# Attention + FFN sandwich: the mix of the next part placed behind W1 and W2 and done in rounded products, two normalizations moved to other engines, the relative bias loaded by GpSimd's queue

### What does this kernel compute?

```python
def attn(x, ln_g, ln_b, W_h, b_h, W_qk, b_qk, os_gamma, os_beta, rel_emb, W_out, b_out):
    normed = layernorm(x, ln_g, ln_b)
    hid = silu(normed @ W_h + b_h);  v, gate = hid[..., :256], hid[..., 256:]
    qk = silu(normed @ W_qk + b_qk)
    quad_q, lin_q, quad_k, lin_k = heads(qk[..., None, :] * os_gamma + os_beta)
    # groups of G = 32 tokens, rows of n = 256 tokens
    sim = einsum('bgid,bgjd->bgij', quad_q, quad_k) / G + rel_pos_bias(rel_emb, G, 128 ** 0.5)
    quad_out = einsum('bgij,bgje->bgie', relu(sim) ** 2, v)
    lin_out = einsum('bde,bgnd->bgne', einsum('bgnd,bgne->bde', lin_k, v) / n, lin_q)
    return (gate * (quad_out + lin_out)) @ W_out + b_out + x

def ffn(x):                        # ternary weights, one scale per output
    h = silu(lin(x, w1)) * lin(x, w2)          # 128 -> 512
    h = gelu(lin(h, h1));  h = gelu(lin(h, h2))   # 512 -> 512
    return lin(h, w3)                           # 512 -> 128

x = x + layernorm(attn(layernorm(x), ...))     # x: 16 x 256 x 128, float32
x = x + layernorm(ffn(layernorm(x), ...))
```

### Which lines change?

1. `mix`: v and the weights are split in high and low halves, and each float32 product becomes three float32r products (high by high, high by low, low by high). ScalarE applies the activation of v a second time for its high half and rounds the weights, VectorE makes their low halves, GpSimd that of v.
2. The loop is turned: W1 and W2 of chunk i stand at the end of the step, ahead of `mix(i + 1)`; the transpose of x1 stands ahead of the similarities; the output projection stands in the middle of H1. VectorE's and ScalarE's work on W1/W2 moves with it.
3. z is normalized on ScalarE, with a mean prepared by GpSimd; x is normalized (the copy for the residual) on GpSimd.
4. The relative bias is spread by GpSimd's queue, ahead of the rounding loads of the FFN weights, which now come after the roots of chunks 0 and 1. ScalarE makes the bias row ahead of the rounding of the attention weights, and the 9 products that only keep TensorE busy become 5, and 3 behind the product of the bias.

```diff
# TensorE
             def mix(i, blocks=range(KH)):
-                pe.wait_ge(v_set, 2 * i + 2)
-                pe.wait_ge(other_set, i + 1)
+                pe.wait_ge(other_lo_set, i + 1)
                 for k in blocks:
                     pe.wait_ge(gate_set, KH * i + k + 1)
                     for r in range(ROWS):
-                        pe.wait_ge(same_set, ROWS * i + r + 1)
+                        pe.wait_ge(same_lo_set, ROWS * i + r + 1)
+                        if k == 0:
+                            pe.wait_ge(v_lo_set, 2 * i + r + 1)
                         for t in range(2):
-                            last = pe.matmul(ps, v_tok[...], weights[...], start=(t == 0), stop=(t == 1))
+                            pe.matmul(ps, hi, by_hi, start=(t == 0), stop=False)
+                            pe.matmul(ps, hi, by_lo, start=False, stop=False)
+                            last = pe.matmul(ps, lo, by_hi, start=False, stop=(t == 1))
                     last.then_inc(mix_ps, 1)
...
             keep_busy(WARM_UP[0])        # 9 -> 5
             (rel_bias product)
+            keep_busy(WARM_UP[1])        # 3
...
             def steps(with_lo):
+                def gated_whole(f):
+                    pe.wait_ge(x1t_hi_set, f + 1)
+                    pe.wait_ge(x1t_lo_set, f + 1)
+                    pe.wait_ge(other_lo_set, f + 2)
+                    gated_layer(f, with_lo)
                 def ffn_and_attention(i, ahead):
                     f = i - 1
-                    pe.wait_ge(x1t_hi_set, f + 1)
-                    pe.wait_ge(x1t_lo_set, f + 1)
-                    gated_layer(f, with_lo)
+                    first_hidden_layer(f, with_lo, WHOLE, range(2))
                     project_out(i)
-                    first_hidden_layer(f, with_lo, WHOLE, range(2))
+                    first_hidden_layer(f, with_lo, WHOLE, range(2, KF))
                     if ahead:
                         turn_x_hat(i + 1)
-                    first_hidden_layer(f, with_lo, WHOLE, range(2, KF))
+                    second_hidden_layer(f, with_lo, WHOLE, range(2))
                     if ahead:
                         project_gate(i + 1, [0])
-                    second_hidden_layer(f, with_lo, WHOLE, range(KF - 1))
+                    second_hidden_layer(f, with_lo, WHOLE, [2])
                     if not ahead:
                         turn_x1_hat(i)
                     second_hidden_layer(f, with_lo, WHOLE, [KF - 1])
...
                         turn_z(f, range(TILES), B_TOK)
+                        turn_x1_hat(i)
                         similarities(i + 1)
                         linear_scores(i + 1)
                         project_gate(i + 1, [1])
-                        turn_x1_hat(i)
+                        gated_whole(i)
                         mix(i + 1)
+                gated_whole(0)
                 with pe.Fori(1, CHUNKS - 1) as i:
# ScalarE
             def activations_v(i, halves=range(2)):
+                    act.activation(v_hi[...], bank[B_V[n]][:, :], ACT.Silu)
                     act.activation(v_tok[...], bank[B_V[n]][:, :], ACT.Silu).then_inc(v_set, 1)
+            def round_same_tile(i):
+                for r in range(ROWS):
+                    act.wait_ge(same_set, ROWS * i + r + 1)
+                    act.copy(w_hi[:, r, 0:4:3, :], same_w[:, r, :, :]).then_inc(same_hi_set, 1)
+            def z_normalize(f):
+                act.wait_ge(minus_mean_set, f + 1)
+                for t in range(TILES):
+                    last = act.activation(z_hat[:, t, :], bank[B_TOK][:, cols(t)], ACT.Identity,
+                                          bias=minus_mean[:, t:t + 1], scale=rstd["ffn"][:, t:t + 1])
+                last.then_inc(z_hat_set, 1)
             # end of a step
                     activations_v(i + 1)
+                    round_x1_hat(i)
                     activations_gate(i + 1, [0])
                     weigh_other_tile(i + 1)
                     activations_gate(i + 1, [1])
-                    round_x1_hat(i)
+                    silu_w1(i, blocks=[0])
+                    round_same_tile(i + 1)
+                    silu_w1(i, blocks=range(1, KF))
+                    z_normalize(i - 1)
# VectorE, end of a step
                     z_statistics(f)
                     bias_similarities(i + 1)
+                    low_x1_hat(i)
                     square_relu(i + 1)
+                    low_other_tile(i + 1)
                     weigh_same_tile(i + 1)
-                    z_normalize(f)
-                    low_x1_hat(i)
+                    gated_product(i, 0)
+                    low_same_tile(i + 1)
+                    gated_product(i, 1)
+                    low_h0(i, 0)
+                    for m in range(2, KF):
+                        gated_product(i, m)
+                        low_h0(i, m - 1)
+                    low_h0(i, KF - 1)
# VectorE, a step's x1_normalize without a further chunk
-                    x1_normalize(i)
-                    low_gelu2(f, 0)
-                    low_gelu2(f, 1)
+                low_gelu2(f, 0)
+                low_gelu2(f, 1)
+                x1_normalize(i)
# GpSimd, start
             root_x(0)
-            (six loads of ffn_hi)
+            pool.wait_ge(rel_row_set, 1)
+            (four loads of rel_bias)
             pool.wait_ge(att_split, 1)
             root("x0", 1)
             root_x(1)
+            (six loads of ffn_hi)
+            low_values(0)
             pool.wait_ge(bout_in, 16)
             add_b_out(0)
             root("att", 0)
+            low_values(1)
```

More of the change, by code:

```diff
@@ L45 @@
 KEEP_BUSY = 1
-WARM_UP = 9
+WARM_UP = 5, 3
 WAIT_NORM, WAIT_SPLIT = 3, 5
@@ L95, in build @@
         low_halves = ffn[:, :].bitcast(U16).rearrange("p (n h) -> p n h", h=2)[:, :, 0]
-        scratch = sb("scratch", [P, FFN_COLS], BF16)
         vec = sb("vec", [P, VEC_COLS])
@@ L130, in build @@
         v_tok = sb("v_tok", [P, TILES, HID])
+        v_hi = sb("v_hi", [P, TILES, HID], F32R)
+        v_lo = sb("v_lo", [P, TILES, HID], F32R)
         gate_t = sb("gate_t", [P, KH, CHUNK])
@@ L134, in build @@
         attn = sb("attn", [P, TILES, P])
-        weights = sb("weights", [P, ROWS, 4, P])
-        same_tile, other_tile = weights[:, :, 0:4:3, :], weights[:, :, 1:3, :]
+        same_w = sb("same_w", [P, ROWS, 2, P])
+        w_hi = sb("w_hi", [P, ROWS, 4, P], F32R)
+        w_lo = sb("w_lo", [P, ROWS, 4, P], F32R)
         gated_t = sb("gated_t", [P, KH, CHUNK])
@@ L148, in build @@
         silu_t, h0 = silu_h0[:, 0:KF, :], silu_h0[:, KF:2 * KF, :]
+        scratch = silu_h0[:, :, :].rearrange("p m n -> p (m n)").bitcast(BF16)
         h0_hi = sb("h0_hi", [P, KF, CHUNK], F32R)
@@ L157, in build @@
         z_hat = sb("z_hat", [P, TILES, DIM])
+        mean_root = sb("mean_root", [P, TILES])
+        minus_mean = sb("minus_mean", [P, TILES])
         z_tok = x_norm
@@ L215, in build @@
         same_ps, same_set, other_ps, other_set = sem("same_ps"), sem("same_set"), sem("other_ps"), sem("other_set")
+        v_lo_set, same_hi_set, same_lo_set, other_lo_set = (
+            sem("v_lo_set"), sem("same_hi_set"), sem("same_lo_set"), sem("other_lo_set"))
         sim_ps, sim_biased, attn_set = sem("sim_ps"), sem("sim_biased"), sem("attn_set")
@@ L226, in build @@
         h2_ps, g2_hi_set, g2_lo_set = sem("h2_ps"), sem("g2_hi_set"), sem("g2_lo_set")
+        mean_root_set, minus_mean_set = sem("mean_root_set"), sem("minus_mean_set")
         w3_ps, z_set, z_tok_ps, z_copied, z_hat_set, out_ready = (
@@ L285, in _ @@
             sp.sem_inc(out_free, 16)
+            sp.sem_inc(z_hat_set, 1)
             load_residual(0)
@@ L294, in _ @@
             load_x(2)
[L296 to L300, removed]
             with sp.Fori(1, CHUNKS - 2) as i:
@@ L385, in mix @@
                     for r in range(ROWS):
-                        pe.wait_ge(same_set, ROWS * i + r + 1)
+                        pe.wait_ge(same_lo_set, ROWS * i + r + 1)
+                        if k == 0:
+                            pe.wait_ge(v_lo_set, 2 * i + r + 1)
                         for t in range(2):
[L388 to L391, removed]
+                            ps = bank[B_GATE[k]][:, r * ROW:(r + 1) * ROW]
+                            hi, lo = (v[:, 2 * r + t, k * P:(k + 1) * P] for v in (v_hi, v_lo))
+                            by_hi, by_lo = (w[:, r, 2 * t:2 * t + 2, :].rearrange("p a q -> p (a q)")
+                                            for w in (w_hi, w_lo))
+                            pe.matmul(ps, hi, by_hi, start=(t == 0), stop=False)
+                            pe.matmul(ps, hi, by_lo, start=False, stop=False)
+                            last = pe.matmul(ps, lo, by_hi, start=False, stop=(t == 1))
                     last.then_inc(mix_ps, 1)
@@ L395, in project_out @@
                 pe.wait_ge(gated_set, KH * i + KH)
+                if follows_another(i):
+                    pe.wait_ge(z_hat_set, i)
```

(108 more changed lines are left out.)

3 lines of the change are left out of this document (1 added, 2 removed).

### What did one profiled run look like?

How to read it: one execution, slowest core, us unless ns; L and a number is a source line. 1 busy time by engine, 2 the same in 40 slices (tenths; PEclk the granted TensorE clock), 3 DMA queues, 4 the chain that set the end, 5 groups by cost and what they waited for, 6 DMA issues and landing times.

```text
span 311.3 us, 5001 instructions
## 1 busy us (share of the span) xinstructions
PE 289.4 (93%) x1568; PEld 243.1 (78%) x1568; DVE 233.2 (75%) x677; ACT 176.5 (57%) x290; POOL 117.1 (38%) x156
## 2 busy tenths in 40 slices
PE   6945979899999999999999999999999999999990
PEld 3644867688987898888988898889888898777990
DVE  4605585897788868986989778886898678757854
ACT  2550562367655674558356765567355845676980
POOL 2521123513482336333561348333633354112702
PEclk9795989999999999999999999999999999999997
DMA  6990010001020102001020102010200002000011
GB/s 159 397 373 12 2 34 0 2 1 35 3 67 0 34 0 67 0 0 34 1 66 0 34 0 67 0 34 0 67 0 0 0 0 67 0 2 0 2 34 39
DMA packets 14913, 12.71 MB, mean 41 GB/s; under 512 B 1043, under 2 KB 13205, under 8 KB 14901
## 3 DMA queue, kind: packets, MB, share of 16 engines
q1 hardware_dynamic: 13792, 9.47, 10.1%
q0 software_dynamic: 864, 2.88, 2.5%
q10 hardware_dynamic: 244, 0.20, 0.2%
HBM read 10.44 MB, written 2.10 MB: 40 GB/s over the span
## 4 chain that ended last, share of the span: by engine, by line
PE 82%; DVE 6%; DMA 4%; ACT 2%; issue 2%; POOL 2%; SPq 1%; DVEq 0%; POOLq 0%
PE bank L415 25%; PE bank L416 24%; PE bank L388 10%; DMA rel_bias<-rel_row 4%; PE bank L398 4%; PE bank L371 2%; PE bank L362 2%; PE bank L375 2%; PE bank L484 2%; PE bank L478 1%; PE bank L406 1%; PE bank L341 1%; PE bank L343 1%; PE bank L342 1%; PE bank L354 1%
## 5 line engine op out<-in xcount | busy, mean ns | idle before, releaser
L663 ACT ACTIVATE gelu_t<-bank,vec 128x512 f32<-128x512 f32 (+1 forms) x72 | 47.1, 654 | 52.9 <-PE bank L416 52.4
L415 PE MATMUL bank<-h_hi,ffn_hi 128*128 128x512 f32 (+1 forms) x180 | 66.3, 377 | 0.5 <-DVE h_lo L880 0.5
L416 PE MATMUL bank<-h_lo,ffn_hi 128*128 128x512 f32 (+1 forms) x180 | 64.9, 369 | 0.0
L415 PE MATMUL bank<-g_hi,ffn_hi 128*128 128x512 f32 (+1 forms) x144 | 51.9, 370 | 0.0
L416 PE MATMUL bank<-g_lo,ffn_hi 128*128 128x512 f32 (+1 forms) x144 | 51.9, 370 | 0.0
L388 PE MATMUL bank<-weights,v_tok 128*128 128x256 f32 x128 | 32.6, 413 | 8.4 <-DVE weights L827 8.4
L415 PEld LDWEIGHTS bank<-h_hi,ffn_hi 128*128 128x128 f32 x180 | 33.8, 188 | 7.3 <-issue 1.0
L655 ACT ACTIVATE silu_h<-bank,vec 128x512 f32<-128x512 f32 (+1 forms) x36 | 23.0, 641 | 29.0 <-PE bank L416 29.0
L416 PEld LDWEIGHTS bank<-h_lo,ffn_hi 128*128 128x128 f32 x180 | 33.8, 188 | 5.1
L894 DVE TENSOR_TENSOR h_lo<-gelu_t,h_hi 128x512 fp32r<-128x512 f32 (+1 forms) x36 | 26.7, 760 | 12.8 <-ACT h_hi L665 12.8
L388 PEld LDWEIGHTS bank<-weights,v_tok 128*128 128x128 f32 x128 | 26.1, 209 | 12.6 <-issue 8.6
(11 more groups left out here) (124 smaller groups left out, 562.6 us busy)
## 6 DMA issues: line engine op xcount, KB each, us to landing
ffn<-in_ffn_w SPq DMA_DIRECT2D x5, 512.0 KB, 9.6
ffn_hi<-in_ffn_w POOLq DMA_DIRECT2D x5, 512.0 KB, 11.4
x_res<-in_x SPq DMA_DIRECT2D x8, 256.0 KB, 2.9
x_in<-in_x SPq DMA_DIRECT2D x7, 256.0 KB, 2.9
out_x<-y_out SPq DMA_DIRECT2D x7, 256.0 KB, 2.4
att<-in_att_w SPq DMA_DIRECT2D x1, 320.0 KB, 4.7
ffn<-in_ffn_w SPq DMA_DIRECT2D x1, 256.0 KB, 14.4
ffn_hi<-in_ffn_w POOLq DMA_DIRECT2D x1, 256.0 KB, 14.1
```

Source lines behind the costliest of these rows:

```text
L415: pe.matmul(ps, ffn_hi[:, w], hi, start=start, stop=False)
L416: return pe.matmul(ps, ffn_hi[:, w], lo, start=False, stop=stop)
L663: act.activation(gelu_t[:, m, s], bank[b0 + m][:, s], ACT.Gelu, scale=col(scale + m))
```

### How fast was the old version?

| | |
|---|---|
| median of 3 runs | 314.02 us (312.62 to 314.56) |
| the profiled execution: its time, its span | 313.07 us, 311.3 us |
| mean granted TensorE clock | 0.971 of full |
| PE busy, share of the span | 289.4 us, 93% |
| DVE | 233.2 us, 75% |
| ACT | 176.5 us, 57% |
| POOL | 117.1 us, 38% |
| from 0 to 20 us: PE busy, granted clock | 16.84 us, 0.91 |
| from 20 to 41 us | 13.51 us, 0.84 |
| from 41 to 81.3 us | 37.25 us, 0.96 |
| from 160 to 240 us (of the loop) | 80.00 us, 1.00 |
| from 280 to 311.3 us (the end) | 23.52 us, 0.93 |

### What was predicted before the run?

The prediction took TensorE to bound the loop and the relative bias's load to bound the start. Sum: 314.0 - 0.5 (loop) - 2 (start) + 1.5 (end) = 313.0 us, range 308.0 to 317.5.

### Did it help?

The kernel now needs 7.0% more time.

The changed kernel took 337.03 us (median of 4 runs, 332.85 to 337.76) against 314.29 us: a ratio of 1.070, 95% interval 1.060 to 1.080. It is 22.7 us slower, where no clear change was forecast. The profiled execution has a span of 335.3 us at a mean granted clock of 0.972.

The account below looks back on a forecast made before the run.

Parts of the forecast that it names:

- the loop's term: Loop, 6 steps: cheaper mix on TensorE, expected to be eaten by new waits; -3 to +3, likeliest -0.5 us.
- the saving on TensorE (0.4 us): Loop's mix: 24 rounded products take about 2.85 us instead of 3.27 us, 0.4 less a step.
- two of the new waits: Loop: other tiles' low half about half a microsecond late for W1; the last W2 may wait for VectorE, no size given.
- slow case: Turned step stalls about 1 us at bank 3 and h0 in 6 steps: 318.5 us; chance of over 1% slower 0.22.
- The start, "-2 us": Before the loop: earlier bias starts first mix 3.8 us earlier; losses leave -1 us, better clock makes it -2 us.
- a better clock: First mixes, at the start: better clock than before could give 1 to 2 us more.
- The end, "+1.5 us": Last step: later output projection, x1's normalization behind two more low halves; x1's transpose waits some 2 us longer: +1.5 us.

### Why was the prediction wrong?

**The main cause: the mix in three rounded products.** It was meant to save TensorE 0.4 us a step, and does (2.86 us instead of 3.27); but it brings a second activation of v and a rounding on ScalarE, 1.9 us of low halves on VectorE and 2.5 us of them on GpSimd, all of it on the way to TensorE's next products. With the mix alone put back to plain float32 the changed kernel took 317.3 us instead of 337.0, 19.7 of the 22.7 us. The other way round, the kernel before with nothing but the rounded mix took 329.7 us, 15.1 us more, 2.5 us a step. So it costs by itself, and not only in the turned loop. Its price is not one number: with two orders on VectorE and GpSimd mended (below) it was 12.3 us.

**The step that failed: the loop's term, "-3 to +3, likeliest -0.5 us".** The prediction took TensorE as the bound of the loop, so that reordering would neither gain nor, by itself, cost. It priced the saving on TensorE (0.4 us) rightly and named two of the new waits, for the other tiles' low half ahead of W1 (half a microsecond; 0.4 measured) and for VectorE in the last W2 (0.5 measured). It stopped there, and put the rest of VectorE's and GpSimd's new work at nothing. Followed round the whole step, VectorE's new work and order make TensorE wait in three more places: 1.0 us for the low half of the GELU at the head of H2, 0.2 to 0.4 us for that of x_hat, 0.2 to 1.0 us for the last low half ahead of W3. The step grew by 3.2 us, not by 0, which is 19 us in six steps. The prediction's slow case had "about 1 us" of stall a step, less what the cheaper mix gives back, and came to 318.5 us: the kind of cost was right and two of its places, but the waits alone were 2.5 us a step, and with the mix's saving added back the step lost 3.6 us.

**The largest single wait came from an order, not from load.** VectorE's queue held the normalization of the next x one low half behind its statistics, so that it idled 1.85 us for GpSimd's root, with the GELU's further low halves queued behind it. With that normalization moved two places back, behind the sum of the attention's output and x, the same work took 325.9 us, 11.2 us less. It isn't additive to the mix: with the mix alone put back the root came earlier, VectorE idled 0.8 us there, and five of TensorE's six waits behind it went too. With the mix put back, this order and GpSimd's together (its root for x1 ahead of the normalization of x) the kernel took 310.8 us, 1% below the kernel before. That gain is the start's: the loop's first transposes of x_hat, the turn allowed for, came 9.4 us earlier, while a step was still 0.6 us longer than before.

**A suspect that is cleared in part.** The normalization of x takes 3.3 to 3.8 us a step on GpSimd, straight ahead of the root that x1's normalization waits for. Putting the root first gave less than 2 us (335.3 us), since the wait moved to W1: 1.9 us of waits there in five steps became 4.8. Only with VectorE's order mended too did it gain, 2.8 us. So its place ahead of the root is not what made the kernel slow. What the normalizations of x and z cost or gave where they now are, no run shows, as none puts them back; nor was the loop turned alone.

**The start, "-2 us", was too hopeful.** It came to +0.8 us. The bias came early enough (used at 18.7 us instead of 25.0), and the place of v's low half behind six weight loads was seen. But the prediction put the first mix at 23.3 us; it began at 26.2, as the queue reached v's low half only at 24.8. Of these 2.9 us, 2.55 lie ahead of the roots: the first similarities began at 16.9 us instead of 14.4, which the prediction had left where they were. It also counted on a better clock, and the 4.5 us of idle time brought half clock in the first mix (0.21 us a product); the second ran at half clock too. With v's low half ahead of the loads, the first mix began at 22.2 us and at full clock, and the kernel took 331.5 us; 3.5 us of the 5.5 gained are the edit's by the profiles, and 1.7 us lie in an opening that it doesn't touch. With the mix in float32, both mixes ran at full clock and the first transposes of x_hat in the loop came 8.6 us earlier: with it the start is 7.8 us ahead of the kernel before by the profiles, so the rest of the change does gain there, and the rounded mix took it away again. The fall of the clock behind the idle time agrees with the Trainium skill, "TensorE: Matmul & The Clock Gate", section "What's actually happening", by which the engine's recent activity sets its clock to one of two levels. No run here isolates what made the second mix run at half clock: the kernel with the float32 mix idles 1.1 and 0.6 us ahead of it and keeps full clock, those with the rounded mix idle 2.1 and 1.3 us and don't, and the kernel before took 5.4 us for it with idle times of 1.1 and 0.6 us.

**The end, "+1.5 us", was right in kind.** The prediction let the transpose of x1 in the last step wait "some 2 us longer" and entered 1.5, without saying why; it waited 2.9 us instead of 0.4, 2.5 us longer. It is the same 2.9 us in all kernels with the turned loop. The whole stretch behind the last transposes of x_hat, less one step's growth, lost 3.8 us.

### What carries over to other kernels?

Splitting a product in rounded halves moves work from TensorE, where it is counted in tenths of a microsecond, to three engines that feed it; price the added low halves and roundings on the way to the next product, not the product. Ask of each queue what stands behind an instruction that waits for another engine: here moving one normalization two places back gave 11 of the 23 us back. Waits that follow each other round a loop don't add: take one away and look at whether the next one grows, before trusting the sum.

### What did the runs show of the hardware?

- VectorE's instructions with two SBUF inputs took longer beside a GpSimd tensor_tensor of 128x512. In the kernel before with the rounded mix alone, the square of the similarities took 1.52 us at 194.79 us, beside the making of v's low half; in the kernel before it took 0.69 us at 150.19 us, beside a GpSimd root of 128x4 (also a tensor_tensor). In the kernel after, two low halves of the GELU took 2.37 us beside the addition of the output bias and 1.28 us without it:

```profile
185.94 2.37 DVE L941 TENSOR_TENSOR h_lo<-gelu_t,h_hi 128x512 fp32r<-128x512 f32 x2
...
190.55 1.28 DVE L941 TENSOR_TENSOR h_lo<-gelu_t,h_hi 128x512 fp32r<-128x512 f32 x2
```

  The Trainium skill, "SBUF — State Buffer", section "Who interferes with whom", says that a VectorE instruction with two SBUF inputs contends with a GpSimd instruction that reads SBUF. Beside a tensor_tensor of 128x512 (1.3 to 1.7 us) the traces agree: 0.8 to 1.1 us more. Beside GpSimd's normalization of x, a tensor_scalar of 128x128 that reads SBUF as well, they don't:

```profile
183.89 0.69 DVE L902 TENSOR_TENSOR x<-y_hat,x_res 128x512 f32<-128x512 f32 x1
```

  This addition, with both inputs in SBUF, falls into the normalization's 3.80 us from 182.22 us and takes no longer than elsewhere. So the low halves of v on GpSimd weren't free for VectorE, while the normalization of x slowed nothing there that these traces show.
- The normalization of x (four tiles of 128x128) took 3.3 to 3.8 us on GpSimd, and 1.1 us on VectorE in a step of the kernel before.
- A short wait costs TensorE more than its length: 1.01 us of idle time put the next product 1.17 us late.
